# K before Q, the second norm's transposes in another bank one step later, and a new order of adds in the expert loop

### What does this kernel compute?

```python
# x: 64 x 128 x 256; 16 heads of 16; 8 experts with 512 hidden units, each takes its best 1024 of 8192 tokens
def xattn(q, k, v, mask, Wq, bq, Wk, bk, Wv, bv):
    Qh, Kh, Vh = heads(q @ Wq + bq), heads(k @ Wk + bk), heads(v @ Wv + bv)
    scores = einsum('bqhd,bkhd->bhqk', Qh, Kh) / sqrt(10.)
    scores = where(mask == 0, -1e9, scores)
    return einsum('bhqk,bkhd->bqhd', softmax(scores), Vh)
def ffn(x, Wg, W1, W2, W3):
    scores = (x @ Wg.T).T
    top_vals, token_idx = top_k(scores, 1024)
    xg = x[token_idx]
    h = silu(xg @ W1[e].T) * (xg @ W3[e].T)
    y = (h @ W2[e].T) * softmax(top_vals)[..., None]
    return zeros_like(x).at[token_idx].add(y)
x = x + tanh(g_xattn) * xattn(layernorm(x), ctx, ctx, mask, ...)
x = x + tanh(g_ffn) * ffn(layernorm(x), ...)
```

### What was edited?

K takes the place of Q in the projections (step 1) and Q that of K (step 2), on every engine. On GpSimd the first norm's chain of scales moves from behind the splits of step 1 to ahead of those of step 2. The second norm's transposes write `pv_ps`, the bank of the values' product, in steps 0 and 1 of the group after; their order behind `o_ps` goes, the router and what follows it come one step later, and normalising the last two rows moves to step 3. In the expert loop GpSimd adds expert e ahead of gathering e+2, the list of places to add at is written in the hidden phase, and the exponential of the token weights comes in the W2 phase.

```diff
# sync
                 if b.j == 2:
+                    stack_k(g.on(1))
+                if b.j == 3:
                     place_scores(g.on(-3))
+                    store_rows(g.on(-3))
                     stack_q(g.on(1))
-                if b.j == 3:
-                    store_rows(g.on(-3))
-                    stack_k(g.on(1))
# gpsimd
+                if b.j == 2:
+                    ln1(g.on(2))
                 for m in range(KD):
                     if b.j == 1:
-                        split_q(g.on(1), m)
-                    if b.j == 2:
                         rest_k(g.on(1), m)
                         split_k(g.on(1), m)
+                    if b.j == 2:
+                        split_q(g.on(1), m)
                 if b.j == 0:
                     ln2_scales(g.on(-2))
-                if b.j == 1:
-                    ln1(g.on(2))
# scalar
-                    act.activation(xn2_t[:, k, :], o_ps[:], ACT.Copy).then_inc(xt2_out, 1)
+                    act.activation(xn2_t[:, k, :], pv_ps[:], ACT.Copy).then_inc(xt2_out, 1)
...
-                if b.j == 0:
-                    xt2_copy(g.on(-3), 1)
-                if b.j == 3:
-                    xt2_copy(g.on(-2), 0)
+                if b.j < 2:
+                    xt2_copy(g.on(-3), b.j)
...
-                if b.j == 2:
+                if b.j == 3:
                     normalise2(g.on(-2), (2, 3))
# tensor
                 if q == 0:
+                    if b.j in (1, 2) and back.ok:
+                        pe.wait_ge(xt2_out, back.times(2, b.j))
...
-                    o_free(pe, b.group, OT_AT, b.j)
+                    wait(pe, ot_out, use.times(1))
...
-            def xn2_back(g, k, at):
+            def xn2_back(g, k, b):
                 if g.ok:
-                    o_free(pe, *at)
+                    last = b.back(4)
+                    pe.wait_ge(pv_out, last.times(1, 1) if last.ok else NB)
+                    if k == 1 and not b.back(3).ok:
+                        pe.wait_ge(xt2_out, g.times(2, 1))
                     pe.wait_ge(xn2_done, g.times(4, 4))
...
-                    if (b.j, q) == (3, 0):
-                        xn2_back(g.on(-2), 0, (g, q, b.j))
-                    if (b.j, q) == (0, 0):
-                        xn2_back(g.on(-3), 1, (g, q, b.j))
+                    if q == 0 and b.j < 2:
+                        xn2_back(g.on(-3), b.j, b)
# expert loop: gpsimd, scalar, vector
         for e in range(E):
+            add(e)
             gather(e + 2, range(HT))
-            add(e)
...
-            weigh(e + 1)
+                if st == 4:
+                    weigh(e + 1)
...
+                if n == 3:
+                    list_to_add(e)
...
+            raw(e + 1)
...
-            list_to_add(e)
             tokens_lo(e + 1, 2)
-            raw(e + 1)
             tokens_lo(e + 1, 3)
```

More of the change, by code:

```diff
@@ L284, in f_bank @@
         return m_ps if i == 1 and isinstance(g.k, int) and g.k == 0 and g.p == 0 else f_ps
[L288 to L305, removed]
     with nc.Block() as block:
@@ L395, in _ @@
             load_x(Group(0, 0, NG))
+            load_c(Group(0, 0, NG))
+            load_const(wk_sb[:], square(wk), s_wk)
+            load_const(bk_sb[:], bk, s_wk)
+            load_const(mask_nat[:], mask, s_misc)
             load_const(wq_sb[:], square(wq), s_wq)
             load_const(bq_sb[:], bq, s_wq)
[L398 to L401, removed]
             load_const(wv_sb[:], square(wv), s_wv)
@@ L413, in _ @@
             sp.wait_ge(s_bias_st, 16)
-            stack_q(Group(0, 0, NG))
+            stack_k(Group(0, 0, NG))
             for u in range(GB):
@@ L418, in _ @@
             load_c(Group(0, 1, NG))
-            stack_k(Group(0, 0, NG))
+            stack_q(Group(0, 0, NG))
             def step(sp, b):
@@ L516, in _ @@
             for m in range(KD):
-                split_q(g, m)
-            for m in range(KD):
                 rest_k(g, m)
                 split_k(g, m)
+            for m in range(KD):
+                split_q(g, m)
             ln1(Group(0, 1, NG))
@@ L551, in hi_q @@
                 if g.ok:
-                    f_wait(g, 2 + m)
+                    f_wait(g, 4 + m)
                     if m == 0:
@@ L559, in mid_q @@
                 if g.ok:
-                    act.wait_ge(f_free[m], g.times(4, 2))
+                    act.wait_ge(f_free[m], g.times(4, 3))
                     act.activation(q_part[:, MID, m, :], q_rest[:, m, :], ACT.Copy).then_inc(q_mid, 1)
@@ L564, in hi_k @@
                 if g.ok:
-                    act.wait_ge(f_free[m], g.times(4, 3))
+                    act.wait_ge(f_free[m], g.times(4, 2))
                     if m == 0:
@@ L626, in router_out @@
                     act.activation(scores_of(g), m_ps[:, R_AT:R_AT + P], ACT.Copy).then_inc(r_out, 1)
-            act.wait_ge(s_wq, 32)
             g = Group(0, 0, NG)
@@ L633, in _ @@
             for m in range(KD):
+                hi_k(g, m)
+                mid_k(g, m)
+            act.wait_ge(s_wq, 32)
+            for m in range(KD):
                 hi_q(g, m)
                 mid_q(g, m)
-            for m in range(KD):
-                hi_k(g, m)
-                mid_k(g, m)
             normalise(Group(0, 1, NG), range(GB))
@@ L648, in step @@
                 if b.j == 1:
+                    hi_k(f, 0)
+                if b.j == 2:
                     hi_q(f, 0)
-                if b.j == 2:
-                    hi_k(f, 0)
                 neg_hi(b.back(1))
-                if b.j == 0:
-                    xt2_copy(g.on(-3), 1)
-                if b.j == 3:
-                    xt2_copy(g.on(-2), 0)
+                if b.j < 2:
+                    xt2_copy(g.on(-3), b.j)
                 if b.j == 2:
@@ L663, in step @@
                 if b.j == 1:
+                    mid_k(f, 0)
+                if b.j == 2:
                     mid_q(f, 0)
-                if b.j == 2:
-                    mid_k(f, 0)
                 if b.j == 0:
@@ L669, in step @@
                 if b.j == 1:
-                    hi_q(f, 1)
-                if b.j == 2:
                     hi_k(f, 1)
                 if b.j == 2:
+                    hi_q(f, 1)
+                if b.j == 3:
                     normalise2(g.on(-2), (2, 3))
@@ L678, in step @@
                 pv_copy(b.back(3))
-                if b.j == 0:
+                if b.j == 1:
                     router_out(g.on(-3))
                 if b.j == 1:
+                    mid_k(f, 1)
+                if b.j == 2:
                     mid_q(f, 1)
-                if b.j == 2:
-                    mid_k(f, 1)
             steps(act, step)
@@ L714, in make_k @@
                 if g.ok:
-                    dve.wait_ge(f_done, g.times(8, 5 + m))
+                    dve.wait_ge(f_done, g.times(8, 3 + m))
                     dve.wait_ge(s_c[g.p], g.turn(32, 32))
@@ L846, in _ @@
             dve.tensor_scalar(bias_nat[:], mask_nat[:], -1.0, MASKED, ALU.add, ALU.mult).then_inc(s_bias, 1)
+            dve.wait_ge(s_wk, 32)
+            for m in range(KD):
+                make_k(g, m)
             dve.wait_ge(s_wq, 32)
@@ L849, in _ @@
                 rest_q(g, m)
-            dve.wait_ge(s_wk, 32)
             dve.wait_ge(s_wv, 32)
-            for m in range(KD):
-                make_k(g, m)
             for i in range(2):
@@ L864, in step @@
                 if b.j == 1:
+                    make_k(f, 0)
+                if b.j == 2:
                     rest_q(f, 0)
-                if b.j == 2:
-                    make_k(f, 0)
                 if b.j == 3:
@@ L874, in step @@
                 if b.j == 1:
+                    make_k(f, 1)
+                if b.j == 2:
                     rest_q(f, 1)
-                if b.j == 2:
-                    make_k(f, 1)
                 if b.j == 3:
@@ L891, in step @@
                         fold(NG // GB - 1, NG // GB, u)
-                if b.j == 1:
+                if b.j == 2:
                     score_ends(b.group.on(-3))
-                    if at_last(b, NG + 2, 1):
+                    if at_last(b, NG + 2, 2):
                         all_ends()
@@ L897, in step @@
                 for u in range(2, GB):
-                    if at_last(b, NG - 1 + u, 1):
+                    if at_last(b, NG - 1 + u, 2):
                         fold(NG // GB - 1, NG // GB, u)
@@ L925, in front @@
                 elif u < 6:
-                    wt, src = (wq_sb, xn_t) if u < 4 else (wk_sb, c_t[g.p])
+                    wt, src = (wk_sb, c_t[g.p]) if u < 4 else (wq_sb, xn_t)
                     if isinstance(g.k, int):
-                        pe.wait_ge(*((s_wq, 32) if u < 4 else (s_wk, 32)))
+                        pe.wait_ge(*((s_wk, 32) if u < 4 else (s_wq, 32)))
                     if u < 4:
+                        pe.wait_ge(s_c[g.p], g.turn(32, 32))
+                    else:
                         pe.wait_ge(f_free[0], g.times(4, 1))
                         pe.wait_ge(f_free[1], g.times(4, 1))
```

(23 more changed lines are left out.)

### What did one profiled run look like?

How to read it: one execution, slowest core, us unless ns; L and a number is a source line. 1 busy time by engine, 2 the same in 40 slices (tenths; PEclk the granted TensorE clock), 3 DMA queues, 4 the chain that set the end, 5 groups by cost and what they waited for, 6 DMA issues and landing times. The chain is left out here.

```text
span 958.3 us, 22544 instructions
## 1 busy us (share of the span) xinstructions
PE 780.6 (81%) x7256; PEld 612.9 (64%) x7256; DVE 596.4 (62%) x1481; ACT 541.8 (57%) x1065; POOL 394.0 (41%) x791
## 2 busy tenths in 40 slices
PE   3479888978988898898898874118999999999994
PEld 1346666665666566566566663016888888888984
DVE  1358767766766776777586674885574664654540
ACT  2245666565566566666557564645465465465551
POOL 3443354334335324433433311214265465475535
PEclk9789999999999989999899997558999999999998
DMA  4955586668568559567754711503354554552333
GB/s 121 243 136 145 167 232 153 180 189 197 153 168 232 132 159 244 137 181 198 192 152 118 189 60 68 177 17 123 107 88 108 112 77 120 109 79 57 42 36 45
DMA packets 98899, 130.38 MB, mean 136 GB/s; under 512 B 13648, under 2 KB 61936, under 8 KB 98800
## 3 DMA queue, kind: packets, MB, share of 16 engines
q1 hardware_dynamic: 86544, 112.48, 43.5%
q0 software_dynamic: 12288, 17.05, 11.3%
HBM read 52.10 MB, written 25.71 MB: 81 GB/s over the span
## 5 line engine op out<-in xcount | busy, mean ns | idle before, releaser
L590 ACT ACTIVATE p_t<-b_ps 128x512 f32<-128x512 f32 x256 | 147.7, 587 | 58.8 <-PE b_ps L969 57.2
L737 DVE TENSOR_REDUCE m_sb<-a_ps 128x4 f32<-128x512 f32 x256 | 165.2, 676 | 21.7 <-PE a_ps L956 21.0
L956 PE MATMUL a_ps<-k_st,q_st 97*128 97x128 bf16 x1024 | 100.8, 222 | 24.7 <-DMA k_st<-k_part 17.6
L1281 POOL DMA_INDIRECT out<-y,idx_add x64 | 102.2, 1597 | 44.8 <-ACT y L1340 25.9
L1272 POOL DMA_INDIRECT xg<-rows_scratch,idx x64 | 62.6, 978 | 129.3 <-DVE idx L1474 82.9
L489 POOL TENSOR_TENSOR q_part<-q_rest,q_part 128x512 bf16<-128x512 f32 x32 | 36.9, 1154 | 186.2 <-ACT q_part L561 186.2
L956 PEld LDWEIGHTS a_ps<-k_st,q_st 97*128 97x128 bf16 x1024 | 74.4, 99 | 58.1 <-issue 47.2
L969 PE MATMUL b_ps<-q_st,k_st 99*128 99x128 bf16 x1024 | 101.1, 222 | 4.7 <-ACT p_t L590 4.7
L1648 PE MATMUL bank<-x_hi,w_hi 128*128 128x512 f32 x256 | 101.8, 398 | 1.5 <-DVE x_lo L1496 1.5
L1517 DVE TENSOR_TENSOR act_h<-act_h,bank 128x512 f32<-128x512 f32 x64 | 44.0, 688 | 90.8 <-PE bank L1648 48.9
L1648 PE MATMUL bank<-x_lo,w_hi 128*128 128x512 f32 x256 | 100.5, 392 | 0.0
(11 more groups left out here) (207 smaller groups left out, 1702.8 us busy)
## 6 DMA issues: line engine op xcount, KB each, us to landing
q_st<-q_part SPq DMA_DIRECT2D x96, 256.0 KB, 4.9
k_st<-k_part SPq DMA_DIRECT2D x96, 256.0 KB, 4.2
w<-in_w_t SPq DMA_DIRECT2D x24, 512.0 KB, 5.0
rows_scratch<-xg SPq DMA_DIRECT2D x16, 528.0 KB, 4.4
x_in<-in_x SPq DMA_DIRECT2D x16, 512.0 KB, 4.8
c_t<-in_ctx_t SPq DMA_DIRECT2D x16, 512.0 KB, 4.9
x_res<-in_x SPq DMA_DIRECT2D x16, 512.0 KB, 4.1
out<-x SPq DMA_DIRECT2D x16, 512.0 KB, 3.0
```

The costliest lines, as they stand in the source:

```text
L590: act.activation(p_t[b.s % 2][:, 4 * q:4 * q + 4, :], b_ps[q % 2][:].rearrange("p (h s) -> p h s", s=P), ACT.Exp, scale=SCALE).then_inc(ex ...
L737: dve.tensor_reduce(m_sb[b.s % 2][:, 4 * q:4 * q + 4], a_ps[q % 2][:].rearrange("p (h s) -> p h s", s=P), AX_X, ALU.max).then_inc(max_done, 1)
L956: mm = pe.matmul(a_ps[q % 2][:, i * P:(i + 1) * P], q_st[g.p][0:A_K, h, tok], k_st[g.p][0:A_K, h, tok], start=True, stop=True)
L1281: pool.indirect_dma_start(out[:, :], bass.IndirectOffsetOnAxis(ap=idx_add[e % 2][:, st:st + 1], axis=0), y[st][:], None, compute_op=ALU.ad ...
```

### How long did it take before?

| | |
|---|---|
| median of three runs | 958.14 us (957.19 to 958.74) |
| profiled execution, time / span | 960.0 / 958.3 us |
| PE, DVE, ACT, POOL busy | 780.6, 596.4, 541.8, 394.0 us |
| first scores / last scores on PE | 43.7 us / 567.2 us |
| PE busy from 80 to 300 us (attention) | 188.25 of 220 us, granted clock 0.98 |
| PE busy from 332.0 to 344.4 us (one step 3) | 9.48 of 12.4 us, granted clock 0.72 |
| landing of a Q / K stacking DMA | 4.9 / 4.2 us from its issue |
| chain that ended last, experts' matmuls | 18% (L1648), 9% (L1675) |

### What was expected?

TensorE was taken to bound the attention steps. 958 us, less 35 for step 3's stalls, plus 8 for short waits, less 2 for the clock, gave 929 us, range 914 to 946; chances 0.88 faster, 0.04 no change, 0.08 slower.

### What happened to the run time?

The kernel now needs 4.2% more time.

The changed kernel takes 999.14 us (median of 9 runs, 997.0 to 1001.71) against 957.8 us before: ratio 1.0422, 95% interval 1.0398 to 1.0446. It is slower by 41 us. The profiled execution took 999.69 us, its span 997.9 us.

What follows compares the result with a forecast made beforehand.

Steps and rivals of the forecast that it cites:

- step 3 loses its stalls, worth 35 us: Attention step 3: of 40.9 us waiting for normalised rows and the shared bank's copy, all but 5.9 us (drain) goes.
- The reason given: Step 3's rows are late because ScalarE stood 3.71 us at K's middle part, for a GpSimd subtraction behind the first norm's chain.
- the stacked tensor's wait stays as it was: At group starts, TensorE's 17.6 us wait for stacked K, 13.1 of it the kernel's start, was counted as no change.
- The way to a slower end: Stacked Q late behind the norm's chain on GpSimd: 3 us at 15 group starts, 45 us, about 968 us; chance 0.08.
- 2 us come back from the clock: In attention, 2 us are won from steps 3 that ran at a lower clock, 0.72 in one of them.
- 8 us come back as short waits at the values' bank and the projections' bank: In attention, 8 us are lost again to short waits for the values' bank copy and at the projections' bank.
- the expert loop gives nothing: In the expert loop no time is won, as TensorE is busy 282.90 of 284 us there.

### Why was the prediction wrong?

The main cause of the 41 us is an order in the sync engine's list. In step 3 the store of the second norm's rows stands ahead of the six transfers that stack Q for the next group, and the change makes that store wait for row scores that now come a step later. Q's transfers start some 2.8 us after its first part is there (median of 12 groups), and TensorE, which reaches the next group's scores about 5 us into step 3, stands idle: 82.7 us in all, 10.8 of them at the start, against 17.6 and 13.1 us for K before. With Q's stacking moved ahead of that store and nothing else altered, the wait is 37.3 us and the kernel takes 939.7 us, 59 us less than the changed kernel and 1.6% less than the one before.

- **That step 3 loses its stalls, worth 35 us: right as to the stalls.** The waits for normalised rows and for the copy out of the shared bank came to 40.9 us before; 5.0 us in the drain and 1.6 us of another wait at the attention output's bank are left. Step 3 then takes 7.51 us instead of 10.69 once Q is stacked first. The reason given, that ScalarE stands at K's middle part behind GpSimd's chain, held too: with K and Q swapped and the transposes left where they were, that wait fell from 53.8 to 12.1 us and the stalls from 40.9 to 8.7 us. With the transposes moved and the swap left out 7.0 us of them stayed (5.4 and 1.6). So either half of the change was enough for this.
- **That the stacked tensor's wait stays as it was: this step failed, and it decided the result.** The prediction read the 17.6 us for stacked K as 13.1 us of start and little else, and counted no change. But in the kernel before, K's six issues ended 5.0 us into step 3 and one landed 4.2 us after its issue, while TensorE came to the next group's scores only 8.6 us into that step (medians): the stalls were what hid most of the transfer. In the changed kernel TensorE is there 5.0 us into step 3, 3.6 us sooner, and what is stacked last is exposed, K or Q: with Q made ahead of K again in the changed kernel, at least 36.9 us were spent on K (966.2 us). On top of that, the list of the sync engine was not read as a list: I looked at when each part of Q is ready, not at what stands before its transfers.
- **The way to a slower end was named, a late Q, with the wrong cause and too small.** The prediction said that Q would be late by 3 us a group because GpSimd splits its last part behind the first norm's chain, 968 us. Q was late by 5.1 to 6.7 us in each group that has the store ahead, and GpSimd held its transfers for 1.1 us in the whole of attention. GpSimd comes next: with Q stacked first its last part holds Q's transfers for 18.5 us in all, and Q is late by 1.7 us a group.
- **That 2 us come back from the clock: wrong in sign.** In one group of the changed kernel TensorE stands 5.3 us, and in the 3.5 us after that the granted clock is 0.50, its lower level of 1.2 GHz. The same 7256 matmuls are busy for 786.7 us, against 780.6 before and 769.3 with Q stacked first.
- **That 8 us come back as short waits at the values' bank and the projections' bank: undersized.** The values waited 13.9 us for the copy out of their bank, and the projections 24.5 us in all, about as before (23.9). Step 1, which now takes the router and the second half of the transposes from step 0, grew from 8.06 to 9.88 us (9.13 with K and Q swapped alone, 8.88 with the transposes moved alone), and while the end of step 3 is set by a transfer, work that leaves step 3 saves nothing there.
- **That the expert loop gives nothing: right.** TensorE is busy 282.66 of 284 us there, and from the first count of the search to the end it is 354.8 us against 355.4.

Sum, from the two profiles: stacked tensor +65.1 us (82.7 - 17.6), values' bank +13.9, busy time of TensorE +6.1, the two stalls -34.3 (6.6 - 40.9), and -11.7 of waits before scores that no longer show (7.0 us without a releaser in the trace, 6.6 of them where a group's stacked tensor is waited for, and 4.7 us for exponentials), makes +39; the spans differ by 39.6 us.

How the store's harm divides was measured with a 512 KB store of constant data without a wait in its place: Q's wait was 50.8 us with it ahead of Q's transfers and 38.3 us with it behind, against 82.7 us with the store that waits and 37.3 us with Q stacked first. So most of the late Q, 31.9 us of 45.4, is the wait with what follows from it, and 12.5 us the bytes ahead. The Trainium skill, on the page "DMA: Bandwidth & Descriptors", section "Two DMAs through the same engine are not ordered", says that within one queue of one DMA engine descriptors start in order; these traces fit that, for Q landed 1.3 us later behind such a store in the groups looked at (5.15 us from the last issue to TensorE's start against 3.80; medians of 12 groups 4.92 against 3.78), though they do not show the descriptors themselves.

The two halves of the attention change do not simply add. The swap of K and Q by itself gave 962.2 us, the move of the transposes without the swap 966.2 us, both together 999.1 us. The store's wait comes from the move, and it is the swap that puts a tensor ready early behind it; the traces show this. With the move alone the store has been issued 0.8 us before K's first part is complete, with the swap alone 0.3 us before Q's (medians of 12 groups), so in neither does it hold a part that is ready. With both, Q's first part lies ready for 2.8 us.

### What carries over to other kernels?

When a change removes stalls from the step that covers a transfer, work out anew when that transfer is first needed and when its last piece can be issued; the old profile's small wait for it says nothing about the new step. Read the list of the engine that issues DMAs as in-order work like any other: a transfer that the next stage needs goes ahead of a store that nobody waits for, above all if that store has a wait of its own that the change has just moved a step later.

### What did the runs show of the hardware that was not expected?

One issue of a stacking transfer of 256 KB took the sync engine 0.60 us at the median, and 0.78 us for Q in the changed kernel, right behind the store of the rows. Six in a row are then 3.6 to 4.7 us, near the landing of one (4.6 us at the median with Q first, 5.3 us in the changed kernel), so where the first issue stands in the list counted for about as much as the transfer. Why the issues were longer in the changed kernel is open. With a store of 512 KB a group that nothing waits for behind Q, and the scores placed ahead of it, the kernel took 16 us more, though the mean DMA share from 200 to 500 us was about the same (0.72 against 0.71): 10.6 us of it were a longer wait for the small transfers issued next, which landed 4.3 us after their issue at the median against 3.8.
